# Reordered vector work at the first expert, four PSUM banks for its down product, and smaller reorderings at the start and in the last attention steps

### Which function is being tuned?

```python
x = x + attn(layernorm(x), Wq, Wkv, Wo, bo)     # its mask leaves only masked keys: a mean of V
x = x + xattn(layernorm(x), ctx, ...)           # 8 batches x 112 queries, 16 heads; 257 image + 118 text keys
x = x + ffn(layernorm(x), Wg, Wu, Wd, Wr, temperature)

# ffn: all 8 experts are computed for all 896 tokens and weighted by the router
weights = golden_weights(x, Wr, temperature)    # sigmoid, zone test, exp, top-2 fallback, normalisation
gate = einsum('btd,edf->betf', x, Wg)
up = einsum('btd,edf->betf', x, Wu)
h = silu(gate) * up
e_out = einsum('betf,efd->betd', h, Wd)
out = einsum('bte,betd->btd', weights, e_out)
```

### What does the change do?

At the first expert VectorE makes three of the four activation differences in front of the router's work, and puts the router between the later gate and up products; the fourth difference comes after the first three additions into `acc`. ScalarE and GpSimd follow with their orders: the weight splits of expert 1 come earlier, and GpSimd does `w_rest(1, 0)` before the `x_rest` calls. The down product of expert 0 writes the banks 4 to 7 in turn, so that its first four tiles wait for no addition; the later experts keep two banks. For these, VectorE adds tile 0 before it splits the last block of h. In the last steps of attention, the output projection ("o") goes behind the third turning, the turning of x2 ("t2") before it, and the orders of ScalarE, VectorE and GpSimd follow. At the start Wk is loaded and split in two halves of its columns, with the first text context between their loads, and VectorE takes the means ahead of the scale constants and the rest of the first context. The diff, cut (left out: the semaphores of Wk's halves, the same reordering of its splits on VectorE and ScalarE, some places of ScalarE's order early in the program, and moved definitions of unchanged text):

```diff
@@ -70,7 +70,7 @@
 
 STEPS = [((u, b), (v, b)) for b in range(2, B - 1) for u, v in (("k0", "k1"), ("v0", "k2"), ("v1", "k3"), ("v2", "s"))]
 STEPS += [((u, B - 1), (v, B - 1)) for u, v in (("k0", "k1"), ("k2", "k3"), ("v0", "s"), ("v1", "v2"))]
-STEPS += [(None, ("o", 0)), (("o", 1), None)] + [(("o", b), ("t2", b - 2)) for b in range(2, 7)] + [(None, ("t2", 5))]
+STEPS += [(None, ("o", 0)), (None, ("o", 1))] + [(("t2", b - 2), ("o", b)) for b in range(2, 7)] + [(("t2", 5), None)]
 for i, units in enumerate(STEPS):
     UNITS += [("pv", i - 1)] if i else []
     UNITS += [("qs", 1)] if i == QSTEP else []
@@ -322,6 +323,9 @@
                 return 4, 5
             return c % 2, 2 + c % 2
 
+        def down_bank(e, j):
+            return 4 + (NT * e + j) % 2 if e else 4 + j % 4
+
         def pair_of(n, i):
 
             b0 = PAIRS[(NP * n + i) % 3]
@@ -340,8 +344,9 @@
 
         @block.sync
         def _(sp):
-            sp.dma_start(wk_raw[:], wkT).then_inc(d_wk, 16)
+            sp.dma_start(wk_raw[:, :, 0:H2], wkT[:, :, 0:H2]).then_inc(d_wk[0], 16)
             sp.dma_start(txt_raw[0][:], ctx_txt[0]).then_inc(d_txt[0], 16)
+            sp.dma_start(wk_raw[:, :, H2:D], wkT[:, :, H2:D]).then_inc(d_wk[1], 16)
             sp.dma_start(col[:], cols).then_inc(d_small, 16)
             sp.dma_start(txt_raw[1][:], ctx_txt[1]).then_inc(d_txt[1], 16)
             sp.dma_start(X[:], x.rearrange("b q d -> q b d")).then_inc(d_x, 16)
@@ -486,8 +491,8 @@
 
             for c in range(2):
                 begin(("kt", 0, c))
+            pe.wait_ge(wk_lo_done, 1)
             for j in range(2):
-                pe.wait_ge(wk_lo_done, j + 1)
                 pe.wait_ge(txt_lo_done, j + 1)
                 for c in range(2):
                     for k in range(2 * j, 2 * j + 2):
@@ -733,16 +739,21 @@
 
 
             def down(e, part):
+
                 pe.wait_ge(h_lo_done, h_count(e, (4, 8)[part] if e == 0 else (2, 4)[part]))
                 pe.wait_ge(e_lo_done[2], C * (e + 1))
                 for j in DOWN[part]:
                     d = NT * e + j
-                    if d >= 2:
+                    if e:
                         pe.wait_ge(acc_done, d - 1)
-                    else:
+                    elif j >= 4:
+                        pe.wait_ge(acc_done, j - 3)
+                    elif j == 0:
                         pe.wait_ge(hf_done, 3)
+                        until_read(pe, ("lg", 1))
+                        pe.wait_ge(router_dve, 1)
                     for k in range(FC):
-                        mm = mm3(pe, ps[:, 4 + d % 2, :], h_hi[:, k, j * P:(j + 1) * P], h_lo[:, k, j * P:(j + 1) * P],
+                        mm = mm3(pe, ps[:, down_bank(e, j), :], h_hi[:, k, j * P:(j + 1) * P], h_lo[:, k, j * P:(j + 1) * P],
                                  ed_hi[:, k, :], ed_lo[:, k, :], k == 0, k == FC - 1)
                     mm.then_inc(down_mm, 1)
 
@@ -762,6 +773,8 @@
                     pe.wait_ge(hf_done, 8)
                     if i == 1:
                         pe.wait_ge(t_lo_done, 2)
+                    elif i == 2:
+                        pe.wait_ge(acc_done, NT)
                     elif i == 3:
                         pe.wait_ge(t_lo_done, 4)
 
@@ -1028,19 +1047,21 @@
                     key_root(b + 1)
                 if n == QSTEP + 1:
                     query_root(1)
+                if m >= 0 and m < 6:
+                    split_o(m + 1)
                 if m >= 2:
-                    x2_norm(m - 2)
+
+                    xt_out(m - 2)
                 if n + 2 < N:
                     exps(n + 2, 0, 2)
-                dense_out(STEPS[n][0])
+                if m < 2:
+                    dense_out(STEPS[n][0])
                 if m >= 1:
                     x2_root(m - 1)
                 if n + 2 < N:
                     exps(n + 2, 2, 4)
 
                 dense_out(STEPS[n][1])
-                if m >= 0 and m < 6:
-                    split_o(m + 1)
                 if g == 1 and b + 3 < B:
                     ctx_split(b + 3)
                 if n == N - 10:
@@ -1059,6 +1080,8 @@
                     split_e(0, 0, 2, C)
                 elif n == N - 3 or n == N - 2:
                     split_e(0, 1, 2 * (n - N + 3), 2 * (n - N + 3) + 2)
+                if m >= 1:
+                    x2_norm(m - 1)
 
             queries_out(1, 0)
             queries_out(1, 1)
@@ -1109,54 +1131,56 @@
             gate_up(0, 0, 2)
             gate_up(0, 0, 3)
             logits_out(1)
+            raw = [operands(w_raw, s_raw, u) for u in range(2)]
...
+            split_x(0)
+            silus(0, 1, 0)
+            split_w(1, 0, 0)
+            split_h(0, 1, 0)
+            split_x(1)
+            for i in range(1, NP):
+                split_w(1, 0, i)
+            gate_up(0, 1, 1)
+            split_x(2)
             act.preload_act_table_set("natural_log_exp_and_others")
             act.wait_ge(router_dve, 1)
             act.activation(inh[:], z[:], ACT.Exp, scale=-1.0).then_inc(router_act, 1)
             act.wait_ge(router_dve, 2)
             act.activation(zone[:], dist[:], ACT.Exp, scale=-1.0 / 0.1).then_inc(router_act, 1)
             act.activation(fb[:], dist[:], ACT.Exp, scale=-1.0 / 0.3).then_inc(router_act, 1)
-            raw = [operands(w_raw, s_raw, u) for u in range(2)]
...
-            gate_up(0, 1, 0)
-            split_x(0)
-            split_x(1)
-            gate_up(0, 1, 1)
-            split_x(2)
             gate_up(0, 1, 2)
-            for i in range(NP):
-                split_w(1, 0, i)
             gate_up(0, 1, 3)
             split_x(3)
             keep_p1(1, 0)
@@ -1288,6 +1315,10 @@
             dve.tensor_tensor(rmask[:], eye[:], rstd[:].unsqueeze(2).to_broadcast([S, B, HD]), ALU.mult).then_inc(ln0_done, 1)
             dve.wait_ge(wki_hi_done, 1)
             lo(wki_lo[:], wki_raw[:], wki_hi[:]).then_inc(wki_lo_done, 1)
+            dve.wait_ge(sums_mm, 1)
+            dve.tensor_copy(mcorr[:], ps[:, 1, 0:1]).then_inc(dve_own, 1)
+            dve.wait_ge(dve_own, own.next())
+            dve.tensor_scalar(means[:], ps[:, 0, :], mcorr[:, 0:1], 1.0 / S, ALU.subtract, ALU.mult).then_inc(mean_done, 1)
 
             dve.wait_ge(d_small, 16)
             dve.tensor_scalar(qscale[:], col[:, NQ:NQ + C], float(HD) ** -0.5, None, ALU.mult).then_inc(dve_own, 1)
@@ -1297,10 +1328,6 @@
             dve.reciprocal(itemp[:], col[:, TEMP:TEMP + 1]).then_inc(dve_own, 1)
             dve.wait_ge(dve_own, own.next())
             ctx_rest(0)
-            dve.wait_ge(sums_mm, 1)
-            dve.tensor_copy(mcorr[:], ps[:, 1, 0:1]).then_inc(dve_own, 1)
-            dve.wait_ge(dve_own, own.next())
-            dve.tensor_scalar(means[:], ps[:, 0, :], mcorr[:, 0:1], 1.0 / S, ALU.subtract, ALU.mult).then_inc(mean_done, 1)
             dve.wait_ge(turned_mean_mm, 1)
             dve.tensor_copy(meanT[:], ps[:, 2, 0:C * B].rearrange("p (c b) -> p c b", c=C)).then_inc(turned_mean_done, 1)
             dve.wait_ge(mean_v_mm, 1)
@@ -1406,29 +1433,26 @@
             def attend(n):
                 b, g = divmod(n, G)
                 m = n - 4 * (B - 2)
-                if m >= 3:
-                    xt_rest(m - 3)
                 if n + 1 < N:
                     reciprocals(n + 1)
+                if m >= 1:
+                    x2_add(m - 1)
                 if n:
                     unit = STEPS[n - 1][1]
                     if unit and unit[0] == "s":
                         key_mean(unit[1])
                     diagonal(n - 1)
-                if m == 1:
-                    x2_add(0)
-                    x2_sums(0)
+                if m >= 1:
+                    x2_sums(m - 1)
                 if n + 2 < N:
                     maxima(n + 2)
                 if n == QSTEP:
                     q_mean(1)
-                if m >= 1 and m < 7:
-                    x2_add(m)
+                if m >= 2:
+                    xt_rest(m - 2)
                 turned(n)
                 if m >= 1:
                     x2_rstd(m - 1)
-                if m >= 1 and m < 7:
-                    x2_sums(m)
                 if n < 2:
                     key_norm(1, n + 2)
                 if n == QSTEP + 2:
@@ -1535,14 +1559,13 @@
                 dve.wait_ge(h_hi_done, h_count(e, i + 1))
                 lo(h_block(h_lo, i), blk[i][:], h_block(h_hi, i)).then_inc(h_lo_done, 1)
 
-            def add(e, part):
-                for j in DOWN[part]:
-                    d = NT * e + j
-                    dve.wait_ge(down_mm, d + 1)
-                    if e:
-                        dve.wait_ge(acc_done, d - NT + 1)
-                    dve.scalar_tensor_tensor(acc[:, j, :], ps[:, 4 + d % 2, :], wtok[:, j, e:e + 1], acc[:, j, :],
-                                             ALU.mult, ALU.add).then_inc(acc_done, 1)
+            def add(e, j):
+                d = NT * e + j
+                dve.wait_ge(down_mm, d + 1)
+                if e:
```

(96 more changed lines are left out.)

### What does the profiler show before the change?

How to read it: one execution, slowest core, us unless ns; L and a number is a source line. 1 busy time by engine, 2 the same in 40 slices (tenths; PEclk the granted TensorE clock), 3 DMA queues, 4 the chain that set the end, 5 groups by cost and what they waited for, 6 DMA issues and landing times.

```text
span 816.4 us, 12285 instructions
## 1 busy us (share of the span) xinstructions
PE 748.7 (92%) x4631; PEld 627.9 (77%) x4631; DVE 503.6 (62%) x712; ACT 381.8 (47%) x958; POOL 495.4 (61%) x408
## 2 busy tenths in 40 slices
PE   4999999998998978897489999999999999999998
PEld 4778777776777655786479889789798797897986
DVE  4577566667777787547824835736548448366473
ACT  4533667787887778453323414333333234224220
POOL 3753368786778557521893775855947857569500
PEclk9999999999999999999789999999999999999999
DMA  9621011011000201250003111112031121111102
GB/s 303 220 100 40 1 39 40 2 41 39 10 32 20 79 7 53 84 162 0 0 1 104 53 51 52 52 52 76 28 104 53 27 77 53 52 52 51 52 1 90
DMA packets 20618, 48.08 MB, mean 59 GB/s; under 512 B 2016, under 2 KB 2528, under 8 KB 19920
## 3 DMA queue, kind: packets, MB, share of 16 engines
q1 hardware_dynamic: 20560, 47.31, 17.1%
HBM read 43.61 MB, written 1.84 MB: 56 GB/s over the span
## 4 chain that ended last, share of the span: by engine, by line
PE 65%; DVE 21%; issue 6%; ACT 6%; DMA 2%; POOL 0%; SPq 0%; DVEq 0%; ACTq 0%
PE ps L301 19%; PE ps L303 18%; PE ps L302 18%; ACT prob L958 4%; PE ps L618 3%; DVE h_lo L1186 3%; DVE tmp L1527 3%; PE ps L602 2%; DVE blk L1532 2%; DVE nmax L1359 2%; PE ps L634 2%; DMA X<-in_x 2%; DVE u L1527 1%; DVE stats L1198 1%; DVE KR L1251 1%
## 5 line engine op out<-in xcount | busy, mean ns | idle before, releaser
L958 ACT ACTIVATE prob<-ps,nmax 112x257 f32<-112x257 f32 (+1 forms) x256 | 103.8, 430 | 49.8 <-DVE nmax L1359 49.8
L1748 POOL TENSOR_TENSOR prob<-prob,prec 112x1028 f32<-112x1028 f32 x64 | 93.4, 1481 | 31.0 <-DVE prec L1364 30.2
L301 PE MATMUL ps<-ed_hi,h_hi 128*128 128x512 f32 x224 | 89.6, 400 | 23.1 <-DVE acc L1544 20.4
L1845 POOL TENSOR_TENSOR w_res<-w_raw,w_hi 128x512 fp32r<-128x512 f32 x56 | 90.4, 1624 | 32.0 <-ACT w_hi L824 31.3
L1544 DVE SCALAR_TENSOR_TENSOR acc<-ps,wtok,acc 128x512 f32<-128x512 f32 x56 | 41.3, 747 | 87.1 <-PE ps L303 87.1
L302 PE MATMUL ps<-ed_lo,h_hi 128*128 128x512 f32 x224 | 87.7, 392 | 0.0
L303 PE MATMUL ps<-ed_hi,h_lo 128*128 128x512 f32 x224 | 87.7, 392 | 0.0
L1759 POOL TENSOR_TENSOR ed_lo<-ed_raw,ed_hi 128x512 fp32r<-128x512 f32 x32 | 40.9, 1308 | 73.3 <-ACT ed_hi L824 73.3
L302 PE MATMUL ps<-t_lo,w_hi 128*128 128x448 f32 x224 | 82.0, 366 | 0.0
L301 PE MATMUL ps<-t_hi,w_hi 128*128 128x448 f32 x224 | 81.9, 365 | 0.0
L1144 ACT ACTIVATE blk<-blk 128x896 f32<-128x896 f32 x28 | 26.8, 956 | 112.2 <-DVE blk L1527 112.2
(11 more groups left out here) (283 smaller groups left out, 2045.8 us busy)
## 6 DMA issues: line engine op xcount, KB each, us to landing
ed_raw<-in_wd SPq DMA_DIRECT2D x8, 1024.0 KB, 5.5
w_raw<-in_wg SPq DMA_DIRECT2D x7, 1024.0 KB, 5.4
w_raw<-in_wu SPq DMA_DIRECT2D x7, 1024.0 KB, 5.4
ctx_raw<-in_ctxT SPq DMA_DIRECT2D x8, 768.0 KB, 4.6
txt_raw<-in_ctx_txt SPq DMA_DIRECT2D x2, 944.0 KB, 7.8
X<-in_x SPq DMA_DIRECT2D x1, 1792.0 KB, 15.3
out<-acc SPq DMA_DIRECT2D x7, 256.0 KB, 2.0
wk_raw<-in_wkT SPq DMA_DIRECT2D x1, 1024.0 KB, 5.0
```

The source lines that it names most:

```text
L301: pe.matmul(o, wh, xh, start=first, stop=False)
L958: act.activation(prob[g][:, r, k0:k1], ps[0:S, r, k0:k1], ACT.Exp, bias=nmax[:, g, r, kind:kind + 1], accum_out=psums[:, g, r, kind:kind + ...
L1748: pool.tensor_tensor(p, p, prec[:, g, :, kind:kind + 1].to_broadcast([S, R, k1 - k0]), ALU.mult)\
L1845: pool.tensor_tensor(results[u][i], sources[u][i], f(w_hi[u][i][:]), ALU.subtract).then_inc(w_lo_done[u], 1)
```

### What were the times without the change?

| what | value |
|---|---|
| median of 3 runs | 820.51 us |
| profiled execution | 818.25 us, span 816.4 us |
| PE busy | 748.7 us, 92% of the span |
| VectorE (DVE) busy | 503.6 us, 62% |
| GpSimd (POOL) busy | 495.4 us, 61% |
| ScalarE (ACT) busy | 381.8 us, 47% |
| 0 to 10 us: PE busy | 10.00 us by the model of the matmuls' ends, 0 matmuls begun |
| 280 to 320 us: PE busy | 32.66 us of 40 |
| 320 to 340 us: PE busy | 15.87 us of 20 |
| 380 to 390 us: PE busy, granted clock | 5.64 us, 0.84 |
| 400 to 410 us: PE busy, granted clock | 0.00 us, 0.52 |
| 410 to 420 us: PE busy, granted clock | 9.22 us, 0.80 |
| 500 to 600 us: PE busy | 97.17 us of 100 |

### Faster or slower?

Change in run time: -2.9%.

The changed kernel takes 797.31 us (795.81 to 798.62, 4 runs) against 820.68 us before (4 runs): a ratio of 0.9713, 95% interval 0.9668 to 0.9758. The profiled execution took 798.62 us, its span is 796.7 us (before 818.25 and 816.4), PE is busy 752.1 us of it (94%).

A forecast was written before the change was run, and what follows sets the result against it. PE, busy 92% of the span, was taken to bound the kernel, so gains come from its idle time. Terms of -16, -5, -3 and -1 us sum to -25 us, hence 796 us, range 788 to 807 us.

The forecast's parts named there:

- -16 us at the first expert: At the first expert, most of PE's idle time for hf and the first addition, plus low clock, goes: -16 us together.
- of the 17.2 us I expect 2 to 3 us to remain: At the first expert, PE's waits of 4.4 us for hf and 12.8 us for the addition shrink to 2 to 3 us.
- most of the low clock, some 2 us: Behind the first expert's gaps, most of the low clock (0.84 and 0.80) goes with the idle time: some 2 us.
- three of the four activation differences into VectorE's free time before 369 us: At the first expert, three differences fit VectorE's free time before 369 us; the fourth comes behind three additions.
- -5 us at the later experts: In PE's six shorter waits for additions, 7.6 us, adding tile 0 ahead of the last split removes most: -5 us.
- -3 us in the last attention steps: In the last attention steps, the new order hides about half of PE's waits for xt_lo and ot_lo: -3 us.
- -1 us at the start: At the start the 1.8 us wait for the means goes, some returning in the later context split: -1 us.
- The way to the other side: At the first expert, GpSimd's sums slow VectorE's chain, the addition stays late, PE is held up: 824 us; no separate chance.

### Why was the prediction right, and where its terms were off?

The prediction was 796 us, with a range of 788 to 807 us; measured were 797.31 us. The direction and the mechanism hold: waits of PE for VectorE were to go, and they went. That the total is within 2 us is partly luck, since two mis-sized terms offset each other, 16 us forecast and 9.3 us measured at the first expert, 5 us and 9.5 us at the later ones.

**The main cause.** The kernel became faster because PE, busy 92% of the span, no longer stands idle for VectorE's additions of the down tiles into acc. Before, its waits for them were 20.4 us in all, 12.8 us of it at the first expert; after, there is none. Of the 19.7 us by which the profiled spans differ, about half lies in each of two places. At the first expert the stage from its first silu to the first product that reads a split activation difference (t_hi), right behind its last down tile, went from 72.1 to 62.8 us. At experts 1 to 7, the adding of down tile 0 ahead of the last split of h is worth 8.8 us by itself: with that alone put back the kernel took 806.07 us instead of 797.31 us.

**"-16 us at the first expert": right in kind, too large.** It brought 9.3 us. It needs both of its parts: with only the four banks on the kernel before, the stage took 67.6 us (the kernel 814.29 us), with the new orders but two banks 69.5 us (804.82 us). The step that failed is "of the 17.2 us I expect 2 to 3 us to remain": 6.7 us remained, 3.4 us for zT (ScalarE's copy of the router's second logits) and 3.3 us for the last hf (VectorE's product of silu(gate) and up). That most of the low clock, some 2 us, would go with the idle time failed too: the stage less its waits took 72.1 - 17.2 = 54.9 us before and 62.8 - 6.7 = 56.1 us after, 1.2 us more. Shorter waits brought no less of the low clock: by the distances of their starts 16 matmuls ran slow in this stage before, 9 behind the 4.4 us wait and 7 behind the 12.8 us wait, and 22 after, 13 behind the 3.4 us wait and 9 behind the 3.3 us wait. The granted clock was 0.83 of full speed from 360 to 380 us, where it had been 1.00; the matmuls behind the wait for zT started every 0.37 us instead of every 0.21 us, from about 372 to 377 us, which is the 1.2 GHz level.

**Why 6.7 us remained.** The prediction counted VectorE's order as if its instructions kept their times, and put three of the four activation differences into VectorE's free time before 369 us. That step failed too: they ran from 362.98 to 381.8 us. Six of their seven instructions took 2.05 to 2.18 us instead of 1.09 us, beside GpSimd's low parts of the down weights of expert 0, and its sums and low parts of the gate weights of expert 1, which had been moved there as well. Then the tiny router instructions met GpSimd's low parts of the differences: one over 56 columns took 2.04 us, where a like one in the kernel before took 0.19 us. The wait for zT has its cause here: the fourth hf stood behind the slowed first difference, ScalarE waited 7.84 us for it, and its copy of the logits comes after it. The first addition came at 405.85 us, not near 400 us as forecast, but four banks made that harmless; what held PE was the last hf, made at 402.4 us, while PE was ready at 399.9 us for the first block product of expert 1, which waits for it.

Two runs bear on the pieces. With the first difference put behind the last product of the first half, the wait for zT vanished, the longest wait for hf grew to 6.6 us, and the kernel took 798.04 us: it is the length of VectorE's whole chain that counts (46.7 us from the first silu to the last hf, 47.0 us in the whole change), and not the place of the wait in it. With GpSimd's sums of the gate weights left out, three of the difference instructions ran at 1.09 us again and the chain was 45.2 us long, but the kernel took 796.75 us, within the scatter: VectorE then waited 2.63 us for PE instead of 1.50 us, and the later contention stayed. So the contention is shown; that it makes up the whole shortfall isn't, since no run took GpSimd's work away from the router.

The Trainium skill, "SBUF — State Buffer", section "SBUF: two separate sides", says that a pair of ports shared by VectorE and GpSimd is an exclusive lock: when a VectorE instruction has two SBUF inputs, or runs in a mode that uses two ports, and GpSimd works too, whichever starts first holds the pair for its whole instruction and the other is blocked. The trace agrees for the router: the 2.04 and 2.07 us lie beside three GpSimd instructions that took 6.27 us together, 2.09 us each. It agrees as well in what was not slowed: the hf product at 369.26 us, which reads one operand from PSUM, took 0.61 us beside a GpSimd sum (368.46 to 370.46 us).

**"-5 us at the later experts": too small.** It brought 9.5 us. The forecast summed PE's six shorter waits for acc, 20.4 - 12.8 = 7.6 us, and took a part of it. All of it went, and more: the sum of the waits was itself too small. At one of the six (578.9 us) the matmuls' starts show 1.53 us lost where the row says 1.27 us, as the ends that the row goes by are modelled; six times 1.53 us is 9.2 us. With tile 0 added behind the last split again the six waits were back, at 7.5 us by the rows, and the stretch of the later experts took 9.3 us more.

**"-3 us in the last attention steps, -1 us at the start": about right, though one pair of traces said otherwise.** The two profiled executions differ by only 0.9 us up to the first silu. But the kernel with the change at the experts alone took 801.6 us, 4.3 us above the whole change (their 95% intervals overlap), and over eight profiled kernels the new steps are 2.5 us shorter on the mean. PE's waits there changed hands and shrank: from 290 to 345 us they were 10.6 us before, for xt_lo, ot_lo and pt above all, and 7.0 us after, for prob and xn, which ScalarE makes. The forecast counted 4.2 us for xt_lo; 1.8 us of them lay before 100 us and not in these steps. The start gained nothing that can be told: the 1.8 us for the means are gone, but the wait for o_lo rose from 1.4 to 3.4 us and 1.1 us for rmask came up.

**The way to the other side** was that GpSimd's sums, overlapping the router, slow VectorE's whole chain until the addition comes as late as before (824 us). The slowing came, beside the differences for the sums and beside the router for GpSimd's later work, but the addition still came 4.1 us earlier, and four banks left PE only 3.3 us of waiting beside it.

The sum of the terms was 16 + 5 + 3 + 1 = 25 us; the medians differ by 820.68 - 797.31 = 23.4 us, the two profiled spans by 19.7 us.

### What carries over to other kernels?

When an in-order engine feeds a busy one, look for small results that stand behind work nobody waits for: one addition moved ahead of one split, in seven experts, was worth 8.8 us. A deeper buffer and an earlier producer belong together, as each alone runs into what the other removes (at the first expert four banks 4.5 us and the new orders 2.6 us alone, 9.3 us together). Work that is moved into an idle stretch of VectorE isn't priced by its old duration if GpSimd's work is moved there too, and here a wait that was removed in the middle of a chain came back at the chain's end.

### What did the runs show of the hardware?

A VectorE instruction over 56 columns, 0.19 us by itself, took 2.04 us beside GpSimd's subtractions, as long as one of them (2.09 us): a chain of many tiny instructions can suffer far more than its busy time suggests. Not every instruction did: the eight hf products, which read one operand from PSUM, all took 0.61 or 0.62 us, one of them (369.26 us) beside a GpSimd instruction that ran from 368.46 to 370.46 us.

A gap on PE that the rows put at 1.27 us (7.6 us in six) cost the kernel 9.5 / 6 = 1.6 us each. Counted from start to start of the matmuls around one of them it was 1.53 us; the rows of waits go by modelled ends and came out too small.

The low clock went with the gap: with PE idle for 3.4 us before 371 us the granted clock was 0.83 in 360 to 380 us, and with that gap gone and one of 6.6 us before 402 us it was 1.00 there and 0.83 in 400 to 420 us. A shorter gap did not mean less of it: 22 matmuls ran slow at the first expert with 6.7 us of waits, 16 with 17.2 us. Nor did every such gap bring it: in the kernel with the change at the experts alone PE waited 2.8 us before 403 us, and the granted clock was 1.00 in 400 to 420 us.
